# Second attention step projected from staged data, first parts cast by ScalarE, first operand loads on two queues, feed-forward operand loads a pair per slot

### What is the reference?

```python
x = x + attention(layernorm(x), Wq, bq, Wk, bk, Wv, bv, Wo, bo)   # x [4, 1024, 128], 16 heads of 8
x = x + cell(layernorm(x), ...)
# cell: 6 nodes, each with 8 heads of 16, on earlier nodes' outputs:
for c in range(6):
    q = ew[c, 0] * (nodes[in_q] @ We[eq] + be[eq])      # likewise k and v
    o = mha(q, k, v, Wq[c], Wk[c], Wv[c], Wo[c])         # softmax(q k^T / 4) v, then Wo
    nodes[c] = act_w[c] * o + q
out = layernorm(nodes[5])
```

### What does the change do?

Step 1's k (both halves) and the first half of its q are projected in slot 0 of iteration -1, from the normalised tokens and weights staged in SBUF; the second half of q follows in slot 9, and v in slots 11 and 12. The loads of xk, w_a, xv and w_v for that iteration go. For step 0, ScalarE writes the first bf16 part of k and q from PSUM beside the f32 tile, so that VectorE and GpSimd make the other two parts alone. SyncE loads parts 1 and 2 of the first q operands, ScalarE's queue part 0. Batch 0 is normalised and transposed in two halves. VectorE's wait for the small loads moves to iteration 1; the waits for the stored weight sets and the first tokens move to the end of iteration -1. In feed-forward steps, the loads for the first half of the heads, six pairs, are issued a pair per slot from slot 16 on, where they went out together.

```diff
@@ -53,7 +53,8 @@
 AT_END_T, AT_END_B, AT_END_O = (20, 20, 27), 29, 31
-AT_START_K, AT_START_Q, AT_START_V, AT_START_WO, AT_START_X = 9, 11, 13, 14, 17
+AT_START_WO, AT_START_X = 14, 17
+AT_START = [(("k", 0), 0), (("k", 1), 0), (("q", 0), 0), (("q", 1), 9), (("v", 0), 11), (("v", 1), 12)]
 AT_TURN, AT_JOIN = 19, 23
@@ -151,7 +152,7 @@
     if g == G0 + 1:
-        return [(kind, half) for kind, slot in (("k", AT_START_K), ("q", AT_START_Q), ("v", AT_START_V)) for half in range(2) if n == slot]
+        return [use for use, slot in AT_START if n == slot]
     at = [("k", AT_K)] * has_proj(g) + [("q1", AT_Q1)] * has_q1(g) + [("q", AT_Q)] * has_proj(g) + [("v", AT_V)] * has_max(g)
@@ -211,7 +212,7 @@
         "last": 1 * (t == "last"),
-        "loads": 16 * ((2 + has_q1(g)) * (has_proj(g) and g > G0) + 2 * has_max(g) + 2 * carries(g)),
+        "loads": 16 * ((2 + has_q1(g)) * (has_proj(g) and g >= 0) + 2 * (has_max(g) and g >= 0) + 2 * carries(g)),
     }
@@ -485,6 +486,14 @@
+        def split_rest(eng, src, parts, tmp, step, done):
+
+            eng.tensor_tensor(tmp, src, parts[0], ALU.subtract).then_inc(step, 1)
+            eng.wait_ge(step, 1)
+            eng.tensor_copy(parts[1], tmp).then_inc(step, 1)
+            eng.wait_ge(step, 2)
+            eng.tensor_tensor(parts[2], tmp, parts[1], ALU.subtract).then_inc(done, 1)
+
         def flat(region):
@@ -495,12 +504,14 @@
-        def start_loads(eng, which, hg):
+        def start_loads(eng, which, hg, only=(0, 1, 2)):
             for part, t in PART_LOADS[which]:
-                if hg == 0:
+                if part not in only:
+                    continue
+                if hg == 0 or which == 1:
                     eng.wait_ge(s[f"{'kq'[which]}0_stored{part}"], 16)
@@ -538,18 +549,21 @@
                 x_store(0, "xhat_t")
-                for ready, a in ((1, 0), (3, 1), (0, 2)):
-                    sp.wait_ge(s["k_step"] if ready else s["k_split"], max(ready, 1))
+                for a in range(3):
+                    if a == 0:
+                        sc_emptied(sp, G0, None, ("k", 1))
+                    elif a == 1:
+                        sp.wait_ge(s["k0_step"], 2)
+                    else:
+                        sp.wait_ge(s["k_split"], 1)
                     sp.dma_start(parts_ka[0, a], ksp[0:64, a, :]).then_inc(s[f"k0_stored{a}"], 16)
                 start_loads(sp, 0, 0)
+                start_loads(sp, 1, 0, (1, 2))
                 start_loads(sp, 0, 1)
                 sp.dma_start(shift[:, :], ln_b.rearrange("(o c) -> o c", o=1).partition_broadcast(128)).then_inc(s["small_in"], 16)
-                sp.wait_ge(s["set_stored"], 32)
-                sp.wait_ge(s["x_stored0"], 32)
-                loads_for(G0 + 1, None)
                 sp.wait_ge(s["consts"], 1)
@@ -627,6 +641,8 @@
                 for t, (pk, pq) in enumerate([(0, 0), (0, 1), (0, 2), (1, 0), (1, 1), (2, 0)]):
+                    if t and hg == 0:
+                        hold(sp, s["scores_ready"], sc_after(g, None, ("s", 4 * (16 + t) + 3)))
                     sp.dma_start(k_aug[DH * t:DH * t + DH, par, heads, :], src_k[pk]).then_inc(aug_loaded[hg], 16)
@@ -754,8 +770,9 @@
                         x_store(3, what)
-                    for b in range(1, B):
+                    for b in range(B):
                         sp.wait_ge(s[f"x_stored{b}"], 32)
+                    sp.wait_ge(s["set_stored"], 32)
                     sp.wait_ge(s["o_stored"], 16)
@@ -868,7 +885,10 @@
                 kind, half = use
-                w, src_k = (w_a, xk) if g > G0 else (st_a[:, 0, :], xhat_turned[0])
+                w, src_k = (w_a, xk) if g >= 0 else (st_a[:, g - G0, :], xhat_turned[0])
+                w_v_now, src_v = (w_v[:, :], xv) if g >= 0 else (st_v[:, 0, :], xhat_turned[0])
+                if use == ("k", 1) and g == G0:
+                    pe.wait_ge(s["xhat0_high"], 1)
                 if use in (("k", 0), ("v", 0)):
@@ -877,7 +897,7 @@
                         at = 512 * half + 128 * k
-                        last = pe.matmul(bank[:, 128 * k:128 * k + 128], xv[:, at:at + 128], w_v[:, :], start=True, stop=True)
+                        last = pe.matmul(bank[:, 128 * k:128 * k + 128], src_v[:, at:at + 128], w_v_now, start=True, stop=True)
                 else:
@@ -1029,11 +1049,11 @@
             turned_tokens(0, x_in[0], "x0_turned")
-            pe.wait_ge(s["start_norm"], 1)
-            turned_tokens(1, x_norm[0], "xhat0_turned")
+            for half in range(2):
+                pe.wait_ge(s["start_norm0"], half + 1)
+                turned_tokens(1, x_norm[0], "xhat0_turned", range(4 * half, 4 * half + 4))
             pe.wait_ge(s["w_placed"], 3)
             pe.wait_ge(s["xhat0_low"], 1)
-            pe.wait_ge(s["xhat0_high"], 1)
             body(G0, None)
@@ -1064,16 +1084,22 @@
                 act.wait_ge(s["xhat0_turned"], 1)
-                act.activation(xhat_turned[0][:, 512:S], ring[:, 1, 1, :], ACT.Copy).then_inc(s["xhat0_high"], 1)
+                act.activation(xhat_turned[0][:, 0:512], ring[:, 1, 0, :], ACT.Copy).then_inc(s["xhat0_low"], 1)
                 act.wait_ge(s["bias_scaled"], 1)
-                for ready, a in ((1, 0), (3, 1), (0, 2)):
-                    act.wait_ge(s["q_step"] if ready else s["q_split"], max(ready, 1))
-                    act.wait_ge(s["h_step"] if ready else s["h_split"], max(ready, 1))
+                for a in range(3):
+                    if a == 0:
+                        sc_emptied(act, G0, None, ("q", 1))
+                    elif a == 1:
+                        act.wait_ge(s["q0_step"], 2)
+                        act.wait_ge(s["h_step"], 2)
+                    else:
+                        act.wait_ge(s["q_split"], 1)
+                        act.wait_ge(s["h_split"], 1)
                     act.dma_start(parts_qa[0, a], qsp[0:64, a, :]).then_inc(s[f"q0_stored{a}"], 16)
-                start_loads(act, 1, 0)
+                start_loads(act, 1, 0, (0,))
                 start_loads(act, 1, 1)
@@ -1114,8 +1140,9 @@
                     act.wait_ge(s["o_stored"], 16)
-                    for b in range(1, B):
+                    for b in range(B):
                         act.wait_ge(s[f"x_stored{b}"], 32)
+                    act.wait_ge(s["set_stored"], 32)
                 for n in range(SLOTS):
@@ -1151,10 +1178,13 @@
                     tile, col = {"q1": (q1, 0), "q": (q32, 1), "k": (k32, 2)}[kind]
-                    w = w_a if g > G0 else st_a[:, 0, :]
+                    w = w_a if g >= 0 else st_a[:, g - G0, :]
                     rows = HEADS * DKA if attention_proj(g) else D
                                           bias=w[0:rows, 3 * D + col:3 * D + col + 1])
+                    if g == G0:
+                        first = {"q": qsp, "k": ksp}[kind][0:rows, 0, 512 * half:512 * half + 512]
+                        last = act.activation(first, bank[0:rows, :], ACT.Identity, bias=w[0:rows, 3 * D + col:3 * D + col + 1])
                 last.then_inc(s["exp_done"], 1)
@@ -1320,7 +1350,7 @@
             low = slice(0, S // 2)
-            split(pool, s["pool_tick"], q32[0:64, low], [qsp[0:64, a, low] for a in range(3)], rest[0:64, low], s["q_step"], 0, s["q_split"])
+            split_rest(pool, q32[0:64, low], [qsp[0:64, a, low] for a in range(3)], rest[0:64, low], s["q0_step"], s["q_split"])
             pool.wait_ge(s["q_split"], 1)
@@ -1358,20 +1388,20 @@
             dve.wait_ge(s["start_rstd"], 1)
-            for k in range(NB):
-                last = dve.tensor_scalar(x_norm[0][:, k, :], x_in[0][:, k, :], in_mv[:, 0, k, 0:1], in_rstd[:, 0, k:k + 1], ALU.subtract, ALU.mult)
-            last.then_inc(s["start_norm"], 1)
-            dve.wait_ge(s["xhat0_turned"], 1)
-            dve.tensor_copy(xhat_turned[0][:, 0:512], ring[:, 1, 0, :]).then_inc(s["xhat0_low"], 1)
+            for half in range(2):
+                for k in range(4 * half, 4 * half + 4):
+                    last = dve.tensor_scalar(x_norm[0][:, k, :], x_in[0][:, k, :], in_mv[:, 0, k, 0:1], in_rstd[:, 0, k:k + 1], ALU.subtract, ALU.mult)
+                last.then_inc(s["start_norm0"], 1)
+            dve.wait_ge(s["xhat0_turned"], 2)
+            dve.tensor_copy(xhat_turned[0][:, 512:S], ring[:, 1, 1, :]).then_inc(s["xhat0_high"], 1)
             start_mean(1)
             sc_emptied(dve, G0, None, ("k", 1))
-            split(dve, s["dve_tick"], k32[0:64, :], [ksp[0:64, a, :] for a in range(3)], tmp_k[0:64, :], s["k_step"], 0, s["k_split"])
+            split_rest(dve, k32[0:64, :], [ksp[0:64, a, :] for a in range(3)], tmp_k[0:64, :], s["k0_step"], s["k_split"])
             sc_emptied(dve, G0, None, ("q", 1))
             high = slice(S // 2, S)
-            split(dve, s["dve_tick"], q32[0:64, high], [qsp[0:64, a, high] for a in range(3)], tmp_q[0:64, :], s["h_step"], 0, s["h_split"])
```

(16 more changed lines are left out.)

### What does the profiler show before the change?

One profiled execution on the slowest core, in us unless ns is written; L12 is line 12 of the kernel. 1 busy time (PEld: TensorE's weight loads), 2 busy tenths in 40 slices (PEclk: granted clock), 3 DMA queues, 4 the chain that ended last, 5 costly groups with the idle time before them and its releaser, 6 DMA issues.

```text
span 3115.3 us, 85265 instructions
## 1 busy us (share of the span) xinstructions
PE 3001.5 (96%) x36592; PEld 1228.1 (39%) x36592; DVE 2534.8 (81%) x2359; ACT 2391.4 (77%) x4651; POOL 834.2 (27%) x760
## 2 busy tenths in 40 slices
PE   5999999999999999999999999999999999999997
PEld 1222222222334444444444444444444444444432
DVE  5888898888787888887888888888878888877892
ACT  1588888888777777777787777787777777777776
POOL 6212324324133221223221222221232212232212
PEclk6799999999999999999999999999999999999999
DMA  4323323343533535434445444445435354344301
GB/s 117 92 69 80 76 71 66 69 107 98 106 88 76 112 88 111 93 95 85 107 90 113 93 97 85 101 95 109 90 74 113 86 113 93 95 85 108 69 27 35
DMA packets 166064, 278.36 MB, mean 89 GB/s; under 512 B 40763, under 2 KB 72635, under 8 KB 165542
## 3 DMA queue, kind: packets, MB, share of 16 engines
q1 hardware_dynamic: 164438, 271.53, 40.2%
q10 hardware_dynamic: 1248, 1.38, 0.2%
HBM read 187.24 MB, written 85.95 MB: 88 GB/s over the span
## 4 chain that ended last, share of the span: by engine, by line
PE 87%; ACT 5%; DVE 4%; issue 2%; DMA 1%; POOL 1%; SPq 0%; ACTq 0%; POOLq 0%; DVEq 0%
PE acc L945 27%; PE sc L913 27%; PE ring L925 22%; PE sc L884 5%; ACT probs L1135 4%; DVE mx L1471 3%; PE sc L880 2%; PE ring L894 2%; ACT ctx_t L1179 0%; POOL xhat L1277 0%; PE ring L904 0%; DMA res_sb<-resid 0%; PE sc L835 0%; SPq L507 0%; PE sc L865 0%
## 5 line engine op out<-in xcount | busy, mean ns | idle before, releaser
L1471 DVE TENSOR_REDUCE mx<-ring 128x1 f32<-128x1024 f32 x2048 | 2428.5, 1220 | 487.7 <-PE ring L925 469.7
L1135 ACT ACTIVATE probs<-sc 128x512 f32<-128x512 f32 x4096 | 2151.4, 603 | 534.4 <-PE sc L913 529.9
L925 PE MATMUL ring<-k_aug,q_aug 96*32 96x512 bf16 (+1 forms) x13312 | 1576.1, 382 | 44.8 <-DVE mx L1471 20.2
L913 PE MATMUL sc<-q_aug,k_aug 99*32 99x512 bf16 (+1 forms) x13312 | 1553.1, 381 | 37.1 <-ACT probs L1135 25.4
L945 PE MATMUL acc<-probs,v_sb 128*32 128x512 f32 x8192 | 1082.8, 595 | 5.8 <-ACT ctx_t L1179 3.9
L913 PEld LDWEIGHTS sc<-q_aug,k_aug 99*32 99x32 bf16 (+1 forms) x13312 | 437.7, 95 | 906.6 <-ACT probs L1135 528.3
L925 PEld LDWEIGHTS ring<-k_aug,q_aug 96*32 96x32 bf16 (+1 forms) x13312 | 437.2, 96 | 538.5 <-DVE mx L1471 252.4
L479 POOL CAST msp<-mx 128x32 bf16<-128x32 f32 x64 | 13.4, 210 | 1280.2 <-DVE mx L1471 1280.2
L945 PEld LDWEIGHTS acc<-probs,v_sb 128*32 128x32 f32 x8192 | 247.5, 110 | 220.5 <-issue 82.9
L479 POOL CAST ksp<-k 128x1024 bf16<-128x1024 f32 (+1 forms) x31 | 32.1, 1035 | 823.9 <-ACT k L1156 823.2
L1249 POOL TENSOR_TENSOR ctx_t<-ctx_t,rden_b 128x2048 f32<-128x2048 f32 x31 | 141.4, 4561 | 50.0 <-DMA rden_b<-rdens 50.0
(11 more groups left out here) (139 smaller groups left out, 925.3 us busy)
## 6 DMA issues: line engine op xcount, KB each, us to landing
k_aug<-parts_k SPq DMA_DIRECT2D x288, 128.0 KB
q_aug<-parts_q SPq DMA_DIRECT2D x288, 128.0 KB
parts_k<-ksp SPq DMA_DIRECT2D x24, 768.0 KB, 4.4
parts_q<-qsp SPq DMA_DIRECT2D x24, 768.0 KB, 3.6
xv<-xt SPq DMA_DIRECT2D x32, 512.0 KB, 5.5
res_sb<-resid SPq DMA_DIRECT2D x32, 512.0 KB, 6.9
xk<-xt SPq DMA_DIRECT2D x31, 512.0 KB, 3.7
rden_b<-rdens SPq DMA_DIRECT2D x248, 64.0 KB, 2.3
```

What stands on the lines that cost most here:

```text
L913: last = pe.matmul(bank[m, :], k_aug[rows, g % 2, h, 128 * kc + m.start:128 * kc + m.stop], q_aug[rows, g % 2, h, 512 * qh:512 * qh + 512] ...
L925: last = pe.matmul(region[m, half, :], q_aug[rows, par, h, 128 * qb + m.start:128 * qb + m.stop], k_aug[rows, par, h, 512 * half:512 * hal ...
L1135: act.activation(probs[:, n % PRING, score_head(g, n, j), :], bank, ACT.Exp).then_inc(s["exp_done"], 1)
L1471: dve.tensor_reduce(mx[:, at // 16, at % 16 // 2, h:h + 1], region, AX.XY, ALU.max).then_inc(free, 1)
```

### How fast was the old version?

| | |
|---|---|
| median of 3 runs | 3113.41 us (3112.07 to 3115.17) |
| the profiled execution's own time | 3117.2 us |
| its span | 3115.3 us |
| TensorE matmul busy | 3001.5 us, 96% |
| VectorE busy | 2534.8 us, 81% |
| ScalarE busy | 2391.4 us, 77% |
| GpSimd busy | 834.2 us, 27% |
| mean granted TensorE clock | 0.983 |

### Did it help?

The edit saved 0.71% of the run time.

| | before | after |
|---|---|---|
| median | 3114.29 us (3112.07 to 3116.24, 4 runs) | 3093.09 us (3089.97 to 3095.47, 4 runs) |
| ratio after/before | | 0.9929, 95% interval 0.9917 to 0.9941 |
| profiled execution's own time | 3117.2 us | 3089.97 us |
| its span | 3115.3 us | 3088.2 us |

The change took 21.2 us off the medians (3114.29 - 3093.09). The profiled pair lies further apart, 27.1 us of span: the profiled run after the change is the fastest of its four.

A forecast was written before the change was run, and what follows sets the result against it. The prediction took TensorE as the bound in the feed-forward stretch and stacked waits as the start's loss. Gains of 3.8 us (TensorE resuming earlier) and 3.60 (q), pacing zero, sum to 7.4: 3106 us, range 3099 to 3113.

The forecast's parts named there:

- The step that failed: Feed-forward stretch: TensorE is busy 1593.52 of 1600 us, so pacing twelve loads over six slots gains zero.
- The start: Kernel start: projections from staged data in idle time, VectorE not waiting for small loads; TensorE resumes maxima 3.8 us earlier.
- TensorE's return: Start: TensorE resumes maxima at about 44.5 us instead of 48.3, from landing 42, eviction 0.7, half of q 1.8.
- the sum: Small loads' landing at the start: 2.4 us later for 30 operand loads, not 24, less about 1.4; 42 us.
- The q term: Chain up to the scores: step 1's q projection, 3.60 us at half clock, goes.
- The way to slower: Feed-forward steps: SyncE, held until slot 21, delays row-maximum transfers, half a microsecond per step; about 3118 us; slower 0.07.

### Why was the prediction wrong?

It expected 3106 us, 7.4 us less than the 3113.41 it started from, and 3099 to 3113 for the range; the kernel took 3093.09, against 3114.29 before. The direction was right, the size too small by more than half. Two causes of about the same size made the gain (a step is the work on one batch and node or half of the heads; a feed-forward step takes some 94 us, in 32 slots): a start with fewer waits, worth 12.9 us without the rest of the change (3114.97 to 3102.11), and feed-forward loads that no longer hold up TensorE's instructions, worth 9.0 to 13.4. The prediction had the first, too small, and not the second.

- **The step that failed: "pacing twelve loads over six slots removes no wait that sets the end; I count zero for it."** The measured value of pacing is 9.0 us with it alone taken out of the changed kernel (3102.11 against 3093.09), and 13.4 us with it alone put into the kernel before (3101.55 against 3114.97). In the traces feed-forward steps 10 to 30 give 13.9 us in both pairs: 1986.2 and 1985.9 us with the twelve loads together, 1972.3 and 1972.0 with a pair per slot; the rest of the difference lies outside these steps and between runs. This is the main cause of the miss: the start alone, at 3102.11, would have lain inside the range. The prediction read a TensorE that is busy 1593.52 of 1600 us as one with nothing to gain. Most of those 6.5 us were a wait of its own kind: twelve loads issued together filled the DMA engines for 13.6 to 15.9 us; TensorE's instructions come over the same engines, 16 KB every 9.0 us on average; a refill that came due inside the burst started up to 17.1 us after the one ahead, and TensorE stood still, up to 2.4 us between two matmul starts, and went on 2.9 to 3.9 us after that refill had started. With a pair of loads per slot the refills pass, at that place no more than 7.8 to 11.1 us apart, by step, and the gaps are gone. With 64 small matmuls at the start, which move the refills by half a period and leave every load alone, the gaps moved to other steps, the five that had been named ahead; so the cause is the refill's place in the burst, and not the loads' bytes as such.
- **What a gap costs beyond itself.** In the kernel before, the granted clock was 0.66 of full on average in the 5 us behind the longest gap, and full around it: 1.2 GHz for a part of them, 2.4 GHz before and after (below: window, its length in us, busy us of TensorE, its weight loads, VectorE, ScalarE and GpSimd, then granted clock, DMA share and GB/s). That step took 97.9 us, 4.0 over the undisturbed 93.9, with a gap of 2.4. It is the only one of the seven gaps behind which the granted clock fell; the other six steps were 0.6 to 2.3 us over 93.9.

```profile
...
2304.00:2318.60 14.60, 14.60 (x232) 6.38 (x224) 13.02 (x12) 11.66 (x24) 0.00 (x0) 1.00 1.01 144
2318.60:2322.00 3.40, 1.61 (x27) 0.48 (x23) 2.22 (x2) 1.33 (x3) 0.00 (x0) 1.00 0.04 5
2322.00:2327.00 5.00, 5.00 (x52) 2.75 (x55) 2.45 (x2) 2.22 (x4) 0.00 (x0) 0.66 0.01 3
2327.00:2340.00 13.00, 13.00 (x207) 7.28 (x202) 11.14 (x10) 11.09 (x22) 0.92 (x4) 1.00 0.27 91
...
```

- **The start: right mechanism, term too small.** It foresaw that the projections would leave the path, that VectorE would start without the small loads, that ScalarE would still wait for them, and that this wait would then hold TensorE. All four are in the trace. It put TensorE's return at 44.5 us; it was 40.78. The small loads were to land at 42 and landed at 38.14. They were issued from 33.17 us on, 1.0 earlier than before, where the sum had them 1.0 later: the 30 operand loads ahead of them took 10.7 us (22.47 to 33.13, 0.36 each) and began 2.2 us sooner, where 0.39 each and 1.4 were assumed. And they landed 3.2 us after the last was issued, where it had been 5.0 (35.97 to 40.93). That the four loads of tokens and weights no longer follow close behind them may be the reason; it was not tried alone. The whole change without the pacing measured 12.9 us, against a sum of 7.4; up to the first score the traces show 12.2 of it without the pacing (112.10 to 99.91 us) and 10.6 with it (112.10 to 101.50).
- **The q term.** 3.60 us were to go from the stretch up to the scores, 3.05 went: nearly right, at half clock before and after (0.50 from 75 to 100 us in both).
- **The way to slower did not come.** SyncE, held up to slot 21 in each feed-forward step, delayed nothing that TensorE waited for: with pacing, the trace lists no wait of TensorE from 1000 to 2790 us.
- The two parts add up within the noise: 12.9 for the start, 13.4 for the pacing, and 26.2 for the changed kernel with its loads in two groups, measured on the same chip. The 21.2 of the change itself come from another set of runs, in which its own times spread by 5.5 us.

### What carries over to other kernels?

Where an engine is nearly always busy and its few waits are put down to "issue", look at the queue that carries its instructions: if a refill is missing for longer than its usual period during a burst of loads, try spreading that burst (here, six loads of 128 KB at a time, up to 8.7 us against a mean period of 9.0, left no gap; twelve, up to 15.9 us, did). This unrolled program used 16 KB of instructions in 9.0 us, and depended on the DMA engines for them as for any load. A nearly full busy share says that little time is idle, not that the idle time can't be had; some 14 us, lost in a few short gaps among 21 steps, were as much as the whole start gave.

### What did the runs show of the hardware?

- A dense burst can hold up the instruction refill: in the kernel before, the longest interval between two refill starts that ends in slots 16 to 22 is 11.2 to 17.1 us in iterations 9 to 28; after, 7.8 to 11.1. Intervals up to 14.1 us left no gap in the kernel before, those from 14.5 us on left gaps of 0.7 to 2.4 us between two starts. In the two other kernels with the undivided burst the line is not as sharp: one interval of 14.9 us left no gap. The Trainium skill, "Runtime: NRT & Kernel Launch", section "Instruction fetch mechanics", says that crossing a block boundary is mostly hidden; the trace after agrees (no "issue" wait in 1790 us), the one before does not (5.3 us of them).
- TensorE lived on about two refills: in all 19 gaps it stood still 16.2 to 17.9 us after the start of the refill ahead of the late one. In these slots it starts 40 matmuls and 40 weight loads in 2.6 us, so the 255 instructions of a refill last an estimated 8.3 us.
- Instruction position alone, 128 instructions more at the start, decided which iterations stalled. Steps 10 to 30 took 1980.1 us with them and 1985.9 without, 5.8 us apart for the same work, in one trace each.
